# A layer norm's scale and shift in a fused layer kernel: from two GpSimd operations to two-pass VectorE operations

## The diff under test

GpSimd's `norm_n_c` (a multiply by the gain and an add of the bias over 128x1024) is taken out of its program. VectorE's last norm step, four tensor_scalar operations `(x - mean) * rstd`, becomes eight scalar_tensor_tensor operations of 128x256: `(x - mean) * gain` and then `that * rstd + bias`. The first block uses the same step in place of `scale_shift`, and waits for the gain and bias ahead of it. TensorE waits for four signals a block rather than two.

```diff
--- before.py
+++ after.py
@@ -599,12 +599,6 @@
                 def norm_n_b(i):
                     rstd(stats, lnw, s["a_stats"], 8 * i + 8, s["a_rstd"], 20 * i + 10)
 
-                def norm_n_c(i):
-                    pool.wait_ge(s["a_norm"], 2 * TILES * (i + 1))
-                    g.tensor_tensor(n32[:, :, :], n32[:, :, :], gB3, ALU.mult).then_inc(s["a_out"], 1)
-                    pool.wait_ge(s["a_out"], 2 * i + 1)
-                    g.tensor_tensor(n32[:, :, :], n32[:, :, :], bB3, ALU.add).then_inc(s["a_out"], 1)
-
                 def norm_t_a(i):
                     rstd(stats, lnw, s["e_stats"], 8 * i + 4, s["e_rstd"], 20 * i)
 
@@ -629,7 +623,6 @@
                     norm_n_b(i + 1)
                     if scatters:
                         scatter(i - 2, TILES, 2 * TILES)
-                    norm_n_c(i + 1)
                     norm_t_a(i)
 
                 rstd_of(lnw, 1, s["a_rstd"])
@@ -639,7 +632,6 @@
                 consts()
                 norm_n_a(1)
                 norm_n_b(1)
-                norm_n_c(1)
                 norm_t_a(0)
                 iteration(1, False)
                 pool.wait_ge(r["padded"], 16 * FILLS)
@@ -971,7 +963,13 @@
                         row_stats(xa_of(i), s["a_stats"])
                     else:
                         dve.wait_ge(s["a_rstd"], 20 * i + 20)
-                        normalise(n32, xa_of(i), s["a_norm"])
+                        for t in range(TILES):
+                            v.scalar_tensor_tensor(out=n32[:, t, :], in0=xa_of(i)[:, t, :], scalar=lnw[:, 0, t:t + 1],
+                                                   in1=gB[:, :], op0=ALU.subtract, op1=ALU.mult).then_inc(s["a_norm"], 1)
+                        for t in range(TILES):
+                            dve.wait_ge(s["a_norm"], 2 * TILES * i + TILES + t + 1)
+                            v.scalar_tensor_tensor(out=n32[:, t, :], in0=n32[:, t, :], scalar=lnw[:, 1, t:t + 1],
+                                                   in1=bB[:, :], op0=ALU.mult, op1=ALU.add).then_inc(s["a_out"], 1)
 
 
                 def residual(i):
@@ -1276,8 +1274,8 @@
                 aggregate(s["a_stats"], 2 * TILES)
                 dve.wait_ge(s["const_pool"], 3)
                 state_lo(0, 0)
+                dve.wait_ge(s["norm_weights_loaded"], 16 * 2)
                 a_step(0, 3)
-                scale_shift(n32, s["norm_weights_loaded"], 16 * 2, s["a_norm"], 2 * TILES, s["a_out"], 0)
                 lo_weights(("h2", 1), 0)
                 nT_lo(0)
                 lo_weights(("h2", 2), 1)
@@ -1552,7 +1550,7 @@
                         last.then_inc(ps, 1)
 
                 def T_nT(i):
-                    pe.wait_ge(s["a_out"], 2 * i + 2)
+                    pe.wait_ge(s["a_out"], TILES * (i + 1))
                     if not (isinstance(i, int) and i == 0):
                         pe.wait_ge(s["s_masked"], 4 * i)
                     transposes(n32, A, s["nT_ps"])
```

## The program it belongs to

```python
def _ln(x, g, b, eps=1e-05):
    mu = jnp.mean(x, axis=-1, keepdims=True)
    var = jnp.mean((x - mu) ** 2, axis=-1, keepdims=True)
    return (x - mu) / jnp.sqrt(var + eps) * g + b

n = _ln(x, ln_g, ln_b)
W1 = _mlp(n, h1_w1, h1_b1, h1_w2, h1_b2)          # gelu MLP, hidden 1024
W2 = _mlp(n, h2_w1, h2_b1, h2_w2, h2_b2)
W3 = jnp.tril(jnp.einsum('bzn,bsn->bzs', W1, W2))
t = jnp.einsum('bzs,bsm->bzm', W3, n)
t = _ln(_gelu(t), ln_g, ln_b)
out = x + _mlp(_ln(x + t, ln_g, ln_b), fm_w1, fm_b1, fm_w2, fm_b2)
# then: x = x + out, a layer norm, and 8 experts (top 2) beside a shared one
```

## Where the time went without the edit

| | |
|---|---|
| median of 3 runs | 1739.41 us (1736.69 to 1739.5) |
| the profiled execution | 1736.58 us |
| its span in the profile | 1734.8 us |
| granted TensorE clock, mean | 0.977 of full speed |
| TensorE matmul busy | 1588.9 us, 92% |
| VectorE busy | 1150.6 us, 66% |
| ScalarE busy | 787.7 us, 45% |
| GpSimd busy | 671.9 us, 39% |

### Its profile

One profiled execution on the slowest core, in us unless ns is written; L12 is line 12 of the kernel. 1 busy time (PEld: TensorE's weight loads), 2 busy tenths in 40 slices (PEclk: granted clock), 3 DMA queues, 4 the chain that ended last, 5 costly groups with the idle time before them and its releaser, 6 DMA issues.

```text
span 1734.8 us, 27519 instructions
## 1 busy us (share of the span) xinstructions
PE 1588.9 (92%) x8745; PEld 1361.1 (78%) x8745; DVE 1150.6 (66%) x2468; ACT 787.7 (45%) x1293; POOL 671.9 (39%) x1026
## 2 busy tenths in 40 slices
PE   5789999999999999999999999999999988998875
PEld 4578888888888888888888888888888877787643
DVE  6466667676767676767676767676767464677845
ACT  5445454545454545454545454545454433453300
POOL 1232343434343434343434343434343101127775
PEclk9899999999999999999999999999999998999987
DMA  8846151212121212121200000010000315999787
GB/s 310 325 181 248 53 203 50 109 53 105 55 102 58 99 62 96 64 93 67 90 37 24 36 24 36 24 36 24 36 24 28 104 64 180 328 306 344 269 277 247
DMA packets 106342, 211.30 MB, mean 122 GB/s; under 512 B 8885, under 2 KB 32106, under 8 KB 106154
## 3 DMA queue, kind: packets, MB, share of 16 engines
q1 hardware_dynamic: 93898, 176.73, 28.4%
q0 software_dynamic: 12384, 33.83, 5.8%
HBM read 72.65 MB, written 137.89 MB: 121 GB/s over the span
## 4 chain that ended last, share of the span: by engine, by line
PE 65%; DVE 13%; issue 8%; POOL 5%; DMA 4%; ACT 2%; SPq 1%; DVEq 1%; ACTq 0%; POOLq 0%
PE bank L294 60%; POOL g_in L680 4%; DMA tokens_by_expert<-state 3%; DVE resid L980 3%; PE bank L1550 3%; PE bank L1724 2%; DVE G_lo L911 2%; DVE stats L930 2%; ACT G L714 1%; DVE xr_early L1046 1%; DVE stats L1036 1%; PE bank L1629 1%; DVE QT_lo L1159 1%; SPq L385 1%; POOL lnw L557 1%
## 5 line engine op out<-in xcount | busy, mean ns | idle before, releaser
L709 ACT ACTIVATE G_hi<-bank,cols 128x512 fp32r<-128x512 f32 x384 | 265.1, 690 | 589.7 <-PE bank L294 589.3
L911 DVE TENSOR_TENSOR G_lo<-G,G_hi 128x512 fp32r<-128x512 f32 x384 | 324.8, 847 | 245.2 <-ACT G L714 245.0
L714 ACT ACTIVATE G<-bank,cols 128x512 f32<-128x512 f32 x384 | 262.3, 683 | 18.5 <-DVE G_lo L911 18.5
L547 POOL TENSOR_TENSOR lnw<-stats 128x4 f32<-128x4 f32 x60 | 24.5, 408 | 496.8 <-DVE stats L930 496.5
L294 PE MATMUL bank<-G_hi,h_w_lo 128*128 128x512 f32 x512 | 200.4, 391 | 13.5 <-DVE G_lo L911 13.5
L294 PE MATMUL bank<-nT_hi,h_w_lo 128*128 128x512 f32 x512 | 207.5, 405 | 3.6 <-issue 1.7
L294 PE MATMUL bank<-nT_lo,h_w_hi 128*128 128x512 f32 x512 | 201.7, 394 | 0.0
L294 PE MATMUL bank<-nT_hi,h_w_hi 128*128 128x512 f32 x512 | 201.1, 393 | 0.0
L294 PE MATMUL bank<-G_hi,h_w_hi 128*128 128x512 f32 x512 | 200.0, 391 | 0.0
L294 PE MATMUL bank<-G_lo,h_w_hi 128*128 128x512 f32 x512 | 199.8, 390 | 0.0
L680 POOL DMA_INDIRECT g_in<-outputs_by_tile,idx_all x128 | 134.4, 1050 | 103.2 <-DMA outputs_by_tile<-y_ring 59.6
(11 more groups left out here) (222 smaller groups left out, 3602.7 us busy)
## 6 DMA issues: line engine op xcount, KB each, us to landing
tokens_by_expert<-state SPq DMA_DIRECT2D x18, 4096.0 KB, 14.2
xs_ring<-tokens_by_expert SPq DMA_DIRECT2D x52, 256.0 KB, 5.2
outputs_by_tile<-y_ring SPq DMA_DIRECT2D x52, 256.0 KB, 5.5
xin<-in_L_attn_x_dram SPq DMA_DIRECT2D x16, 512.0 KB, 3.8
x_between_phases<-resid SPq DMA_DIRECT2D x16, 512.0 KB, 2.6
x_normalised_T<-XR SPq DMA_DIRECT2D x16, 512.0 KB, 4.3
XTc<-x_normalised_T SPq DMA_DIRECT2D x16, 512.0 KB, 7.1
xs_more<-tokens_by_expert SPq DMA_DIRECT2D x26, 256.0 KB, 5.9
```

Of the source, the lines that this page charges most:

```text
L547: g.tensor_tensor(w[2], me, mo, ALU.add).then_inc(done, 1)
L709: a.activation(G[0][:, slot, :], upB[u % 2][:, :], ACT.Gelu, bias=col(B1[j], ht))
L714: a.activation(G32[:, u % 2, :], upB[u % 2][:, :], ACT.Gelu, bias=col(B1[j], ht)).then_inc(s["gelu_done"], 1)
L911: return v.tensor_tensor(dst, src, hi.bitcast(F32), ALU.subtract)
```

## Forecast, written ahead of the run

The prediction took TensorE to bound the kernel where the change acts. From 1739.4 us it took 5 us for the QT_lo wait and 0.5 us at the start, giving about 1734 us, range 1729 to 1740.

## Measured

New time over old: 0.9935, so faster.

The changed kernel takes 1728.77 us in the median of 7 runs, the kernel before 1739.50 us in the median of 7. The ratio is 0.9935, with a 95% interval from 0.9918 to 0.9953: 0.65% faster, about twice the predicted gain.

What follows compares the result with a forecast made beforehand.

Steps and rivals of the forecast that it cites:

- TensorE bounds the block loop and the late QT_lo is what GpSimd's add costs: Block loop: TensorE busy except three short VectorE waits; GpSimd's second operation slows a split to 1.82 us, delaying QT_lo.
- the QT_lo wait is worth 0.4 us a block: Block loop, second QT_lo: removing TensorE's wait saves 12 to 14 times 0.4 us, or 5 us.
- QT_lo is the only thing behind the split: Block loop, VectorE's order: behind the slowed split only the QT_lo at 764.44 was named, to come 1.1 us earlier.
- the added VectorE work is free: Block loop, normalisation: 1.5 us more VectorE work a block delays G_lo splits formed units ahead, so should cost nothing.
- The danger named: Last units of the h part: late splits make TensorE wait another 0.7 us in 14 blocks, about 1749 us; slower 0.08.
- the start gains 0.5 us: First block's norm: 2.55 us plus two operations of 1.23 us become eight of 0.4 to 0.6, some 0.5 us less.
- block 0 is all there is at the start: At the start: only the first block's norm was counted as on the path, for some 0.5 us less.
- The sum: Whole kernel: 1739.4 - 5 - 0.5, about 1734 us.

## Looking back

### Why the prediction was right in direction and wrong in size

The main cause is that VectorE's G_lo split (it forms the low part of G from two inputs in SBUF) could not work beside GpSimd's bias add. In the block read closely, and alike in blocks 3 to 14, the add of 2.75 us ran from 761.21 to 763.96 us, the split that began at 762.69 took 1.82 us in place of 0.69, and the QT_lo behind it, for which TensorE waited, was 1.1 us late. With the operation off GpSimd the split takes 0.68 us, TensorE loses none of that time, and a block takes 85.4 us in place of 86.4. With the bias add alone left out of the kernel before, a block also took 85.4 us and the kernel 0.9936 times its time, against 0.9935 for the change. With equal GpSimd work put back into the changed kernel on unused values, splits were held for longer still and the kernel took 1773.53 us, 31 us more than undoing the change would give: the cause is shown by it, the size is not, as the operations met other splits. With both operations kept on GpSimd but moved ahead of the second half of its scatter, the split took 0.68 us and QT_lo was not late; the scatter was, and the kernel took 1739.97 us.

Point by point:

- *That TensorE bounds the block loop and the late QT_lo is what GpSimd's add costs.* Right, but not all that it costs: with the bias add alone left out, the split took 0.68 us and the wait was gone.
- *That the QT_lo wait is worth 0.4 us a block.* This term of the sum was mis-sized, and with the next one it made the prediction wrong. The 0.4 us was read from a list of waits, which counts idle time only from the modelled end of the matmul before, and these ends overlap. From start to start the step was 0.68 us where 0.11 is usual, and the stretch of QT products 3.33 us in place of 2.70: 0.63 us.
- *That QT_lo is the only thing behind the split.* Missed. VectorE runs in order: the second state sum (768.28 us at its end) stood behind QT_lo, and the second half of TensorE's state products (768.42 us) began with a step of 0.41 us in place of 0.12, another 0.3 us. The list of waits had no row for it; the chain only a piece of "issue" of 0.13 us. So a block paid 0.97 of the 1.13 us by which the split was held. Twelve such blocks and block 2, which paid 1.6 us, make 13.3 us from block 1 to block 15, where 5 had been forecast.
- *That the added VectorE work is free.* Right in the loop. It was 1.8 us a block (1.67 + 1.66 us, overlapping by 0.08, for 1.42), not 1.5, and another 1.7 us on top left the time at 1728.76 us. The danger named, that later splits come too late for TensorE, did not show: its list of waits from 200 to 1300 us has none for a split.
- *That the start gains 0.5 us.* Missed, and its near number is luck. For block 0 VectorE needed 1.9 us less (3.26 us in place of 5.15) and TensorE's transposes began 1.76 us earlier, but the first product with nT only 0.43 us (20.97 us in place of 21.40), as ScalarE formed nT_hi at 18.92 us, hardly earlier than 19.06. And the 0.43 us was lost again: TensorE later waits for a split that stands in VectorE's order behind block 1's statistics, and these wait for block 1's input (landed at 67.79 us, before at 67.58). It waited 12.60 us in place of 11.85 and went on at 69.86 us in place of 69.66.
- *That block 0 is all there is at the start.* Missed. Because of that late input, block 1's norm is on the path too, and the G_lo split that TensorE waits for starts at 84.84 us in place of 82.77. TensorE's wait for it grew from 1.11 to 3.37 us; from 81 to 86 us TensorE was busy for 1.63 us in place of 3.89. Behind the longer wait the clock granted from 86 to 91 us was 0.66 of full speed, a mean between the two levels of 1.2 and 2.4 GHz, where it had been 1.00, and this attention's first products took 4.33 us in place of 2.88. By the attention of block 1 the change had lost 3.0 us. With block 1 done the old way, the start of block 0's attention (85.12 us, before 85.00) and the clock were as before.
- *The sum.* The forecast was -5 and -0.5. Measured were -13.3 in the loop and +3.0 at the start, two misses of opposite sign; they give -10.3 us, against -10.7 between the medians. The last part of the profiled execution, in which nothing was changed, was 2.3 us longer; it took 369.5 us before and 370.4 to 375.3 us in the five other kernels profiled, so no cause in the change is claimed.

Waits between engines for the normalised block were no cause: TensorE's transposes of it followed without a wait before, and leaving out the bias add alone gives the gain of the loop.

The Trainium skill, page "SBUF — State Buffer", section "SBUF: two separate sides", calls the port pair of VectorE and GpSimd an exclusive lock: against a GpSimd operation that reads SBUF, a VectorE operation with two SBUF inputs fully blocks or is blocked. By that rule a held split should end one split's work after GpSimd's operation, however long it waits. The traces agree, with 0.55 us for that work where a split alone takes 0.66 to 0.72. In the seven kernels profiled, all 199 G_lo splits longer than 0.8 us ended 0.54 to 0.56 us after a GpSimd operation over 128x1024 (764.51 after 763.96, 782.35 after 781.80), with durations from 1.14 to 3.58 us.

### What to carry to other kernels

When an in-order engine is held once, follow everything behind it in its order up to the next point where the bottleneck engine needs something: the price is the hold less the slack, and it can be paid in several places. Measure the bottleneck's gaps from start to start of its instructions against an undisturbed repeat (here blocks 0, 1 and 15), not by a list of waits. A stretch that is free in the steady loop can be on the path in the first blocks, where the inputs arrive late, and a gain ahead of a late input is lost when the input is waited for.

### What the runs showed of the hardware

- A VectorE operation is held or not by where it reads. Beside GpSimd's bias add in block 0 (85.79 to 88.20 us, before), two QT_lo operations with one input in PSUM took 1.45 us together and a state sum with one in PSUM 0.69 us, as usual; splits with both inputs in SBUF were held for up to 2.9 us (3.58 us in place of 0.68, with GpSimd's work on unused values). In the changed kernel 15 splits are still held, most of them taking 2.0 us, beside GpSimd's operations of the later norm; TensorE has no wait for a split from 200 to 1300 us.
- The other side seems to pay as well. In the changed kernel an indirect DMA issue of GpSimd that began at 753.12 us took 2.09 us in place of 0.96. Beside it ran two G_lo splits in a row (753.09 to 754.37), straight behind the new passes. The two issues beside the passes themselves took 1.24 and 1.20 us, much as before the change (1.16 and 1.22). No run separates the causes, and it cost nothing here: the scatter ended at 756.47 us and the mask that waits for it began at 762.51.
- GpSimd's same two operations cost 1.0 us a block where they began 1.73 us ahead of the attention's first matmul, and 3.3 us (88.8 against 85.4) where equal ones began 0.56 us ahead of it. The time at which they meet VectorE sets the price, more than their length.
